# Two heads on the two halves of the rows in a fused chain of attentions and experts; experts' weights in five places

### What is the reference?

```python
# L0: cross attention with a padding mask, 16 heads of 8
q = (target @ wq).reshape(b, tq, 16, 8); k = (context @ wk)...; v = (context @ wv)...
scores = jnp.einsum('bqhd,bkhd->bhqk', q, k) * (1.0 / np.sqrt(8))
scores = scores * m - (1.0 - m) * 1e10
out = jnp.einsum('bhqk,bkhd->bqhd', jax.nn.softmax(scores, -1), v).reshape(b, tq, d) @ wo + bo
x = _layer_norm(out + resid, ln_gamma, ln_beta)
# L1: causal self attention, cross attention, experts
x = _layernorm(x + _attn(x, x, x, ..., causal=True), ln1_g, ln1_b)
x = _layernorm(x + _attn(x, encoder_output, encoder_output, ..., causal=False), ln2_g, ln2_b)
router_weights = softmax(xf @ rw + rb); topw, topi = top_k(router_weights, 2); topw = softmax(topw)
h = gelu(einsum('td,edf->etf', xf, w1) + b1); eo = einsum('etf,efd->etd', h, w2) + b2
x = _layernorm(x + einsum('etd,te->td', eo, combine), ln3_g, ln3_b)      # 8 experts, FF 512
# L2: two attentions on 8-bit codes and a gated feed-forward; L3: grouped-query attention and a gated feed-forward
```

### What does the change do?

The stacks of keys no longer have zeros: `k_stack` holds one head on rows 0 to 63 and the other on rows 64 to 127. Each matmul of scores takes only 64 rows of keys and queries, and the matmuls of two heads alternate between the two row halves, each into a bank of its own. The causal mask is added by two 64-row matmuls with halves of the identity instead of one on 128 rows. Transposed blocks are raised in pairs, both `trans` banks at once, after ScalarE has read both; the causal batch of the third key tile pairs heads j and j+2. Context and x of unit u+2 are prepared in unit u, keys and queries of the next unit one or two slots sooner, and a stack's reads are issued after both sides' terms have been written. The experts' weights get five places instead of three, the rows of the experts are staged in two chunk buffers instead of one buffer for all, and the gathers and norms behind the experts move to later, spread slots.

```diff
+EXPERT_PLACES = 5
...
-            out.append((g, [[(j, 2, 2 * P, 0), (j + 1, 2, 2 * P, 2 * P)] for j in (0, 2)]))
+            out.append((g, [[(j, 2, 2 * P, 0), (j + 2, 2, 2 * P, 2 * P)] for j in (0, 1)]))
...
+def top_place(j):
+
+    return 2 * (j % 2) + j // 2
+
+
+def transposed_with(w):
+
+    u, g = BLOCKS[w][:2]
+    n = (w - FIRST_SLOT[u]) % PER[u]
+    if n % 2:
+        return []
+    return [w, w + 1] if n + 1 < PER[u] else [w]
...
-            if u + 1 < B:
+            if u == 0:
                 at(exact, f, ("ctx", nxt))
                 at(exact, f + 1, ("x", nxt), ("pads", nxt))
+            elif u + 1 < B:
+                at(exact, f, ("pads", nxt))
+            if u + 2 < B:
+
+                at(exact, f + 10, ("ctx", u + 2))
+                at(exact, f + 11, ("x", u + 2))
...
-                    at(exact, f + 2, ("K", nxt))
-                at(exact, f + 3, ("Q", nxt))
+                    at(exact, f + (0 if u else 2), ("K", nxt))
+                at(exact, f + (1 if u else 3), ("Q", nxt))
...
-    for u, slot in ((12, half + 1), (13, half + 2)):
-        items += [(slot, "g", u, n) for n in range(TILES)]
-    for u, slot in ((12, half + 7), (13, half + 14)):
-        items += [(slot, "M4a", u), (slot + 1, "M4b", u), (slot + 2, "M5a", u), (slot + 3, "M5b", u), (slot + 5, "H", u),
-                  (slot + 2, "C", u + 2), (slot + 4, "B", u + 2)]
-    items += [(half + 13, "Q", 16), (half + 16, "K", 16), (half + 20, "V", 16)]
+    items += [(half + 1, "g", 12, n) for n in range(2 * TILES)]
+    items += [(half + slot, "g", 13, n) for n, slot in enumerate((7, 7, 9, 9, 11, 11, 12, 12))]
+    items += [(half + 6, "M4a", 12), (half + 8, "M4b", 12), (half + 9, "C", 14), (half + 10, "M5a", 12), (half + 11, "M5b", 12),
+              (half + 12, "B", 14), (half + 13, "H", 12), (half + 14, "Q", 16), (half + 15, "M4a", 13), (half + 16, "M4b", 13),
+              (half + 16, "C", 15), (half + 17, "K", 16), (half + 18, "M5a", 13), (half + 18, "B", 15), (half + 19, "M5b", 13),
+              (half + 20, "V", 16), (half + 21, "H", 13)]
...
-            for n in range(TILES):
-                at(quant, f + n, ("g", 14, n))
-                at(quant, f + 12 + 4 * n, ("g", 15, n))
-            for v, first in ((14, f + 8), (15, QUANT_BASE[17])):
+            for v in (14, 15):
+                first = QUANT_BASE[v + 2]
+                for n in range(2 * TILES):
+                    at(quant, first + 5 + 3 * n, ("g", v, n))
                 for slot, name in ((0, "M4a"), (2, "M4b"), (4, "M5a"), (6, "M5b"), (8, "H")):
-                    at(quant, first + slot, (name, v))
+                    at(quant, QUANT_BASE[v + 3] + slot, (name, v))
...
-        k_half = put([P, 2, 2, PAIRS, TOKENS], bf16)
+        k_stack = put([P, 2, PAIRS, TOKENS], bf16)
+        masks_f = put([P, 3, 2, P])
...
-        k_half_ctx = put([P, 2, 2, PAIRS, P + 32], bf16)
+        k_stack_ctx = put([P, 2, PAIRS, P + 32], bf16)
...
-        e_now, staged = put([P, 3, 2 * FF + CH]), put([P, EXPERT_BLOCKS, D])
+        e_now, staged = put([P, EXPERT_PLACES, 2 * FF + CH]), put([P, 2, CHUNK, D])
...
+                    def read_keys():
+                        sp.wait_ge(k_out, 48 * (u + 1))
+                        if u >= 2 and u != SELF * B:
+
+                            sp.wait_ge(scoresT_ready, FIRST_SLOT[u - 1])
+                        for s in range(2):
+                            for n, term in enumerate(K_TERMS):
+                                r = slice(s * STACK + n * HD, s * STACK + (n + 1) * HD)
+                                sp.dma_start(keys[r, :, :], k_terms_of[s * HD:(s + 1) * HD, term, :, :])\
+                                    .then_inc(k_stacked, 16)
+
+                    def read_queries(pairs, stacked):
+                        for s in range(2):
+                            for n, term in enumerate(Q_TERMS):
+                                r = slice(s * STACK + n * HD, s * STACK + (n + 1) * HD)
+                                sp.dma_start(q_stack[r, u % 2, pairs, :], scratch["q"].ap()[s * HD:(s + 1) * HD, term, pairs, :])\
+                                    .then_inc(stacked, 16)
+
+                    for side in "kq":
+                        wide, terms_of = (width, k_terms_of) if side == "k" else (TOKENS, scratch["q"].ap())
+                        terms, done, stacked = (K_TERMS, k_out, k_stacked) if side == "k" else (Q_TERMS, q_out, q_stacked)
                         sp.wait_ge(parts_ready, 2 * u + (1 if side == "k" else 2))
                         if u:
                             sp.wait_ge(stacked, 16 * 2 * len(terms) * u)
 
                         for t in range(3):
-                            sp.dma_start(terms_of[:, t, :, :].rearrange("r c k -> c r k"), parts[side][:, t, 0:wide])                                .then_inc(done, 16)
-                        sp.wait_ge(done, 48 * (u + 1))
-                        if u >= 2 and not (u == SELF * B and side == "k"):
-
-                            sp.wait_ge(scoresT_ready, FIRST_SLOT[u - 1])
+                            sp.dma_start(terms_of[:, t, :, :].rearrange("r c k -> c r k"), parts[side][:, t, 0:wide])\
+                                .then_inc(done, 16)
                         if u == SELF * B and side == "k":
-                            sp.wait_ge(k_half_cleared, 1)
-                        if u == 0 and side == "k":
-
-                            continue
-                        if u == 0:
-
-                            for s in range(2):
-                                for n, term in enumerate(terms):
-                                    r = slice(s * STACK + n * HD, s * STACK + (n + 1) * HD)
-                                    sp.dma_start(q_stack[r, 0, 0:2, :], terms_of[s * HD:(s + 1) * HD, term, 0:2, :])\
-                                        .then_inc(q_first, 16)
-                        pairs = slice(0 if u else 2, PAIRS)
-                        for s in range(2):
-                            for n, term in enumerate(terms):
-                                r = slice(s * STACK + n * HD, s * STACK + (n + 1) * HD)
-                                dst = keys[r, s, :, :] if side == "k" else q_stack[r, u % 2, pairs, :]
-                                sp.dma_start(dst, terms_of[s * HD:(s + 1) * HD, term, pairs, :]).then_inc(stacked, 16)
+
+                            read_keys()
+                    if u and u != SELF * B:
+                        read_keys()
+                    sp.wait_ge(q_out, 48 * (u + 1))
+                    if u >= 2:
+
+                        sp.wait_ge(scoresT_ready, FIRST_SLOT[u - 1])
+                    if u == 0:
+
+                        read_queries(slice(0, 2), q_first)
+                    read_queries(slice(0 if u else 2, PAIRS), q_stacked)
...
-                load_rows(0)
-                for c in range(CHUNKS - 1):
+                for c in range(4):
+                    load_rows(c)
+                for c in range(2):
                     store_rows(c)
-                load_rows(1)
-                for c in range(CHUNKS - 1, 2 * CHUNKS):
+                    load_rows(c + 4)
+                store_rows(2)
+                store_rows(3)
+
+                for c in range(2):
+                    load_rows(CHUNKS + c)
+                for c in range(4, 2 * CHUNKS):
                     store_rows(c)
+                    if c + 4 < 2 * CHUNKS:
+                        load_rows(c + 4)
...
+                def half_rows(s):
+                    return slice(s * STACK, (s + 1) * STACK)
...
-                    for s in range(2):
-                        bank = score[at_step % 2][:, s, :]
-                        if is_cross(u):
-                            for j in range(2):
-                                t = 2 * n + j
-                                dst = bank[:, j * CTX:(j + 1) * CTX]
-                                ins = nc.tensor.matmul(dst, q_stack[:, u % 2, c, t * P:(t + 1) * P],
-                                                       k_half_ctx[:, u % 2, s, c, 0:CTX], start=True,
-                                                       stop=(stage(u) != L0))
-                                if stage(u) == L0:
-                                    ins = nc.tensor.matmul(dst, ones_pad, pad_rows[:, u % 2, :],
+
+                    banks = [(half_rows(s), score[at_step % 2][:, s, :]) for s in range(2)]
+                    if is_cross(u):
+                        for j in range(2):
+                            t, of = 2 * n + j, slice(j * CTX, (j + 1) * CTX)
+                            for r, bank in banks:
+                                ins = nc.tensor.matmul(bank[:, of], q_stack[r, u % 2, c, t * P:(t + 1) * P],
+                                                       k_stack_ctx[r, u % 2, c, 0:CTX], start=True, stop=(stage(u) != L0))
+                            if stage(u) == L0:
+                                for r, bank in banks:
```

(139 more changed lines are left out.)

92 lines of the change are left out of this document (40 added, 52 removed).

### Where does the old version spend its time?

The page is one execution under the profiler, slowest core; times in us unless marked ns, Lnnn a source line. Parts: engine busy times, 40 slices in busy tenths (PEclk is TensorE's granted clock), DMA queues, the critical chain, the costliest instruction groups (busy, mean ns, idle before and its releaser), DMA issues.

```text
span 1706.0 us, 27685 instructions
## 1 busy us (share of the span) xinstructions
PE 1189.4 (70%) x8785; PEld 679.7 (40%) x8832; DVE 1101.3 (65%) x3127; ACT 902.0 (53%) x2546; POOL 676.9 (40%) x1048
## 2 busy tenths in 40 slices
PE   2688889999967777778233545444436877888888
PEld 1344445555533335767011211112223543554445
DVE  2465676776555664545688999988875557676633
ACT  1343445445534434543566788798884244454542
POOL 5111100010111132442778788887774135443420
PEclk9899999999989989988555555555557979999999
DMA  5221424321153201130644566675562012111000
GB/s 164 56 43 35 76 49 97 68 56 31 30 103 87 44 21 49 44 84 20 164 98 95 106 124 118 114 128 106 103 106 47 15 30 62 28 38 33 14 1 25
DMA packets 263828, 115.53 MB, mean 68 GB/s; under 512 B 215931, under 2 KB 252675, under 8 KB 261507
## 3 DMA queue, kind: packets, MB, share of 16 engines
q1 hardware_dynamic: 258720, 107.34, 31.0%
q0 software_dynamic: 2048, 4.20, 0.8%
q10 hardware_dynamic: 2912, 2.22, 0.4%
HBM read 38.54 MB, written 16.45 MB: 32 GB/s over the span
## 4 chain that ended last, share of the span: by engine, by line
PE 38%; POOL 17%; DVE 17%; issue 15%; ACT 9%; DMA 2%; SPq 1%; DVEq 0%; another core or an unknown queue 0%; POOLq 0%; ACTq 0%
POOL arena L2179 10%; ACT arena L1479 4%; PE acc L1093 4%; DVE minus_top L1870 3%; PE misc L930 3%; PE trans L1070 2%; POOL inv_total L2168 2%; PE trans L1066 2%; PE score L1032 2%; PE misc L936 2%; PE trans L1218 2%; PE score L1131 2%; PE acc L1091 2%; PE score L1230 2%; PE score L1232 1%
## 5 line engine op out<-in xcount | busy, mean ns | idle before, releaser
L2179 POOL TENSOR_SCALAR arena<-arena,inv_total 128x512 f16<-128x512 f32 (+1 forms) x512 | 300.8, 588 | 56.0 <-DVE inv_total L1946 16.5
L1870 DVE TENSOR_REDUCE minus_top<-score 128x4 f32<-128x616 f32 (+4 forms) x256 | 197.2, 806 | 180.4 <-PE score L1036 71.0
L2042 POOL TENSOR_TENSOR rstd<-spread,minus_half 128x4 f32<-128x4 f32 x36 | 37.0, 1028 | 533.1 <-DVE spread L1560 463.8
L1479 ACT ACTIVATE arena<-score,minus_top,exp_scale 128x512 f32<-128x512 f32 (+1 forms) x340 | 210.4, 625 | 24.2 <-POOL arena L2179 13.0
L1426 ACT ACTIVATE arena<-trans 128x512 f32<-128x512 f32 x240 | 141.2, 597 | 146.8 <-PE trans L1070 143.6
L1175 PE MATMUL score<-arena 32*128 32x512 bf16 (+1 forms) x340 | 68.9, 457 | 153.3 <-ACT arena L1479 152.1
L1517 ACT ACTIVATE arena<-arena,minus_top 128x154 f32<-128x154 f32 x256 | 105.1, 412 | 132.6 <-DVE minus_top L2011 132.4
L1952 DVE TENSOR_REDUCE top_score<-score 128x2 f32<-128x1024 f32 (+1 forms) x128 | 135.7, 1060 | 0.5 <-PE score L1175 0.5
L2199 POOL TENSOR_TENSOR arena<-arena,inv_total 128x512 f32<-128x512 f32 x64 | 66.5, 1040 | 147.4 <-DVE inv_total L2019 133.5
L1070 PE MATMUL trans<-arena 128*128 128x512 bf16 (+2 forms) x383 | 123.3, 331 | 2.0 <-issue 0.9
L1032 PE MATMUL score<-arena 128*128 128x154 bf16 x512 | 71.9, 251 | 57.2 <-issue 49.0
(11 more groups left out here) (283 smaller groups left out, 3083.2 us busy)
## 6 DMA issues: line engine op xcount, KB each, us to landing
arena<-q_terms SPq DMA_DIRECT2D x176, 64.0 KB
late<-arena SPq DMA_DIRECT2D x128, 64.0 KB, 2.0
q_terms<-arena SPq DMA_DIRECT2D x36, 128.0 KB
late<-k_terms SPq DMA_DIRECT2D x64, 64.0 KB
arena<-arena SPq DMA_TRANSPOSE x192, 3.1
by_expert<-zeros SPq DMA_DIRECT2D x2, 1472.0 KB, 16.8
arena<-by_expert SPq DMA_DIRECT2D x10, 256.0 KB, 4.2
from_expert<-arena SPq DMA_DIRECT2D x10, 256.0 KB
```

The lines of the kernel that those rows point to most:

```text
L1479: ins = nc.scalar.activation(probs[:, i % 3, j, of], quant_score[i % 3][:, j, of], ACT.Exp, bias=minus_top[:, at_col:at_col + 1], scale=ex ...
L1870: nc.vector.tensor_reduce(dst, src, axis=AX.X, op=ALU.max, negate=True).then_inc(top_ready, 1)
L2179: ins = nc.gpsimd.tensor_scalar(codes[:, (i - 1) % CODE_SOURCES, j, to], probs[:, (i - 1) % 3, j, of], inv_total[:, at_col:at_col + 1], HA ...
```

### How fast was the old version?

| | us |
|---|---|
| median of 3 runs | 1705.72 (1697.43 to 1717.7) |
| the profiled execution, by its own time | 1707.79 |
| its span | 1706.0 |
| TensorE matmul busy | 1189.4 (70%) |
| TensorE weight loads busy | 679.7 (40%) |
| VectorE busy | 1101.3 (65%) |
| ScalarE busy | 902.0 (53%) |
| GpSimd busy | 676.9 (40%) |

### What happened to the run time?

Faster: a run takes 3.8% less time than it did.

The changed kernel takes 1643.22 us (median; 1639.9 to 1647.44) against 1707.76 us for the kernel before in the same comparison: a ratio of 0.9624, 95% interval 0.9561 to 0.9687. The profiled execution took 1647.44 us, its span is 1645.6 us.

What follows compares the result with a forecast made beforehand. TensorE was taken as the fullest engine in the exact attentions; 74 us less demand was counted as 50 us, plus 8 us among the experts: 1706 - 58 = 1648 us, 8 in 10 within 1605 to 1692.

Steps and rivals of the forecast that it cites:

- tiles on different rows run together: Exact attentions' score matmuls: two heads on two 64-row halves overlap; halving causal passes saves 8.5 and 4.3 us a unit.
- The rival: Halves hardly overlap as loads serialise, doubled masks cost 6 us a causal unit; about 1735 us; slower given 0.08.
- the causal term: Four causal units: halved score passes save 12.8 us, masks charged 3 us; demand falls 4 x 9.8 us.
- the floor set by VectorE: Causal attentions: VectorE's 94 of 135 us sets a floor near 100, so not all saved demand arrives.
- the pairing of the banks: Transposed blocks: ScalarE must read both banks before the next pair; the slower case charged 0.3 us a pair, some 150 pairs.
- the cross attentions: Eight cross units: 3.4 us on transposed passes and about 1 us on direct ones; demand falls 8 x 4.4 us.
- the experts: Expert stage: five weight places and spread gathers win 8 us of the 23.8 us TensorE waits at the up-matmuls.

### Why was the prediction right in its total and wrong in its parts?

**The total.** 1648 us was forecast and 1643.2 measured, but the split was off. The forecast had 50 us before the experts and 8 among them; the traces show 36.5 and 21.6. One error is 13.5 us too much and the other 13.6 too little, so that the total came this near is luck. The main cause of the win is the schedule and the buffers, not the halved score matmuls. With the keys, queries, context and x of the next units raised in their old, later slots the kernel took 1664.7 us (ratio 0.9734 against 0.9624, 1.1% of 1706, or 19 us; the intervals, 0.9683 to 0.9785 and 0.9561 to 0.9687, just touch). With that undone together with the five weight places and the new slots of the experts' items, it took 1675.2 us (0.9821, 0.9795 to 0.9847): 2.0%, 34 of the 64 us, are these three. The remaining 1.8%, 31 us, belongs to the halves, the pairs, the chunked staging, the order of the reads and the sooner scatters. Of that 16.6 us lie before the experts (588.7 us from first to last exponential against 605.3), which is all that the halved matmuls, the pairs and the order of the reads won there with the old schedule, and 13.2 in the expert stage (148.5 against 161.7). No run keeps the new schedule and puts the 128-row matmuls back, so what the halves are worth with it is not shown.

**Right: tiles on different rows run together.** The keys, masks and top rows of two heads, 512 columns wide, took 0.56 us where those of one head took 0.49 before, and 512 matmuls of 154 columns fill 42.9 us instead of 71.9. The forecast had read this from the kernel before, where 384 matmuls on four 32-column tiles fill 53.6 us and 191 on the whole array 74.3. That comparison does not show it, since the whole-array ones stand one by one among other matmuls and fill their full 389 ns. What does is that the 384 fill 140 ns each, less than the 213 ns at which the forecast priced their 512 columns. The rival's premise, that the loads would serialise, is refuted: 512 loads of 100 ns fill 22.7 us. The Trainium skill, page "TensorE: Matmul & The Clock Gate", section "Part 3: Packing small matmuls — row/col tiling", says that a weight load for another row group, or for the background weight buffer, is pulled ahead of running matmuls. The trace agrees: a group of four mask matmuls, each with a load of 95 ns of its own, took 0.11 us.

**Wrong: the causal term.** The forecast took 4 x 9.8 us of TensorE demand off the causal units and expected about two thirds of all demand to show as time, here some 26 us, with the floor set by VectorE near 100 of 135 us. TensorE's busy time there did fall by 33.8 us, near the forecast, but the stage fell by 6.9 us only. The failed step is the conversion: before the change TensorE was busy 218.5 of 239 us, and this looked like a bound. It was one only in part. With the transposed blocks raised one at a time, TensorE was busy 31.5 us longer and the causal stage only 2.0 us longer, no more than it scatters between profiles. Without the mask matmuls, 17.5 us less busy, it was 10.8 us shorter. The waits point to TensorE's fixed order, with short waits for the other engines between its groups, as what ends the stage. The waits of the changed kernel in the causal stage (engine, line, released by: us in total, times, longest):

```profile
ACT arena L1494 <- PE trans L1140: 95.8, 72, 3.3
DVE minus_top L1945 <- PE score L1104: 55.9, 30, 6.1
PEld trans L1134 <- ACT arena L1494: 32.3, 42, 1.2
PEld score L1100 <- DVE minus_top L1945: 20.6, 26, 1.7
```

and of the kernel before:

```profile
ACT arena L1426 <- PE trans L1070: 93.3, 110, 3.1
DVE minus_top L1870 <- PE score L1042: 56.9, 42, 4.2
PEld trans L1066 <- ACT arena L1426: 15.5, 26, 0.8
...
PEld score L1040 <- DVE minus_top L1870: 5.0, 8, 0.8
```

ScalarE and VectorE wait for TensorE as long as before, while TensorE's loads now wait twice as long for ScalarE (32.3 us against 15.5) and four times as long for VectorE (20.6 against 5.0). Each waits for the other in turn, so faster matmuls shorten only their own part of the cycle. The forecast named the pairing of the banks as a loss and sized it too small: without the pairs, and so without their overlap, the stage took the same time within its scatter. The Trainium skill, page "TensorEngine Tiling (Array Packing)", section "Performance Considerations", warns that tiling speeds up TensorE and not the emptying of PSUM; the 2.0 us for 31.5 us of busy time agree.

Within the pairs the overlap still pays: with the same matmuls grouped half by half TensorE was busy 18.4 us longer in the causal stage (203.0 against 184.6), the stage took 243.5 us (+11.4) and the kernel 1656.6 us. Pairs with less overlap are thus worse than no pairs (234.1 us).

**Wrong: the cross attentions.** The forecast gave them 4.4 us a unit, 35 us of demand, for the halved matmuls. Their 28.5 us came mostly from elsewhere. Undoing the early slots alone gave back 9.6 and 14.2 us, 23.8 in all. With the weight places and the experts' slots undone as well, the two stages took 184.3 and 173.2 us, against 187.7 and 178.6 before the change: 8.8 us is what the halves, the pairs and the order of the stack reads won there without the rest. And with the transposed blocks raised one at a time, TensorE was busy 8.2 and 8.9 us longer in these stages, while they took 2.2 us less and 0.5 us more. The forecast put the gain of stacks that are prepared sooner at nothing, and that is the term that failed.

How the early slots gain is open in part. In the trace before, TensorE stood still for 10.1 us in one gap and 8.8 in another at the starts of units, and the weight loads of the direct scores waited 17.4 and 21.1 us in the two stages with no releaser shown. After the change they waited 6.3 and 6.7 us, but with the old slots alone brought back 5.7 and 9.6: these long gaps went with other parts of the change. What grew with the old slots was idle time in waits of at most 5.7 us, by 1.6 and 9.1 us in all, and the busy time of the same matmuls, by 8.4 and 5.9 us, at a granted clock of 0.89 and 0.88 instead of 0.94 and 0.93. In the padded stage nearly as much busy time can come by chance: with three weight places and the early slots kept, it was 0.91 there and TensorE was busy 136.6 us, 6.7 more than in the changed kernel.

**Mis-sized: the experts.** 8 us were forecast, 21.6 came. The term was 8 of the 23.8 us that TensorE idled before the up-matmuls; after the change it idles 3.6 us there. Two parts of the gain were not in the forecast. The stage starts 6.2 us sooner: 7.3 us pass between the last exponential and the first down-matmul instead of 13.5. In the trace before the last scatter of rows ran from 649.83 us, after the last exponential, and TensorE waited 5.4 us for the rows; after the change the last tile's scatters come two slots sooner, the third tile's eleven, and no such wait is left. Every kernel of the study kept this, so it is read from the traces and not isolated. The second part is blocks 29 to 42, 57.0 us before and 39.4 after. There VectorE stood 3.0 us before gathered rows at 750 us, with the next weight copy behind them. More places or other slots each cure most of it: 42.3 us with three places and new slots, 44.1 us with five places and old slots, 50.0 with neither. Of the whole 17.6 us only 7.9 are idle time of TensorE (15.1 to 7.2); 9.7 are its busy time, 41.9 to 32.2 us, for nearly the same count of matmuls while the granted clock rose from 0.79 to 0.94. Blocks 16 to 22 went from 18.5 to 10.7 us too (10.7 also with the places and slots undone), but gave it back: the next block's 5.4 us became 17.3, of which 10.8 are a wait for the second half's rows.

Open is how the 13.2 us that stay in the expert stage with places and slots undone divide between the chunked staging, the clock and the sooner scatters beyond those 6.2 us. The order of the stack reads was also not undone by itself.

### What carries over to other kernels?

A high busy share does not say that an engine's time is the stage's time: ask how much it idles between the steps of a cycle with the engines that empty its banks, and before you halve its work try what a longer busy time costs. Try the slots of the producers by themselves: moving them a few slots sooner was worth 19 us here, and the halved score matmuls with the old slots at most 17. Do not take the longest gap in the trace for the reason, though; here the long gaps stayed away when the slots were put back, and the time was lost in shorter waits and at the lower clock. Two cures of the same wait (more buffers, later consumers) can hide each other in part: undone one at a time they cost 2.9 and 4.7 us in blocks 29 to 42, together 10.6. An experiment that reorders work has to be checked in its trace: grouping the matmuls by half was meant to end their overlap, and in the cross stages it did not.

### What did the runs show of the hardware that was not expected?

The weight loads of the two row halves overlap each other as well as the matmuls: 512 loads of masks with 128 columns, 95 ns each, fill 23.9 us, and doubling the masks' matmuls did not double their time. In the causal stage a group of four mask matmuls, for two heads, mostly took 0.11 to 0.13 us in the chain; before, one 128-row mask matmul for one head took 0.06 us (351.80 to 351.86 us).

The order of the matmuls in the program does not decide alone whether two halves run together. With all matmuls of one half placed ahead of the other half's, 192 top-row matmuls of 389 ns each still filled 38.2 us, as in the alternating order (38.4 us).

Work taken from TensorE can go with a lower clock. Without the causal masks the granted clock of the causal stage was 0.93, against 0.98 with them; 980 matmuls fewer took off 17.5 us of busy time. With the transposed blocks raised one at a time, when it was busy 216 of 234 us, the clock stayed at 1.00. Each is one profile.
